# Macaron layer on eight cores: four feature groups of FFN1 with stationary weights, so that h comes out transposed

## The chip, the cores and the metric

The kernel runs as one program on the 8 NeuronCores of one Trainium2 chip; each core has its own rows of the output, and there is no exchange between cores. The metric is the device time of the slowest core in microseconds (us). Engines are named as in the profile: PE is TensorE's matmul, PEld its weight load, DVE is VectorE, ACT ScalarE, POOL GpSimd, SP SyncE.

## The reference

```python
x = x + 0.5 * ffn(layernorm(x))          # FFN1, mixture of 32 experts
x = x + attn(layernorm(x))               # 16 heads of 16, one shared k and v, causal
x = x + 0.5 * ffn(layernorm(x))          # FFN2, the same weights

def ffn(x):                              # x: [1024, 256]
    probs = softmax(x @ gate_weight.T)                   # 32 experts, top 8
    w = top8 / sum(top8)                                 # 4 primary, 4 secondary
    # a secondary whose best similarity to a primary is >= 0.5 gives its weight to that primary
    combine = sum(one_hot(rerouted, 32) * w)             # [1024, 32]
    for each expert e:                                   # all are computed
        g, u = split(x @ gate_up[e].T)                   # 96 features each
        y += (silu(g) * u) @ down[e].T * combine[:, e]
```

B is 4, T 256, C 256, all in float32.

## The kernel before

A core owns 128 tokens (tile OWN) and also computes FFN1 for the other 128 tokens of its sequence (tile OTHER), because attention needs their k and v; FFN2 runs for OWN alone. Every product that must be exact is split: an operand is its high part (`_hi`, a type that TensorE takes at full rate) plus its low part (`_lo`), and a product is hi·hi + hi·lo + lo·hi (`split_product`).

The 32 x 96 features are cut into 6 groups g of 512 (all 32 experts, 16 features each). A weight chunk is [128, 1024]; a group has three, two for gate and up (a = 0, 1) and one for down. 18 chunks come in by DMA once, in the order of `LOADS`. ACT copies each into `w_hi` (step W, L422), then DVE (step WL, L650) or POOL (step WL, L383) subtracts to get `w_lo`.

A unit is a tile and a group: 12 in FFN1 (0 to 11), 6 in FFN2 (12 to 17). A unit goes through these steps:

- GU u a (PE): x stationary, weights moving: six matmuls of 512 columns into one of three gu banks, 256 columns of gate and 256 of up for the tokens of one tile (tokens on partitions). Then ACT's gate (L468 silu, L466 tanh) and DVE's multiply (L664; L661 and L662 for tanh) make `h`, tokens x features.
- CW u (POOL, L294): h times the expert weight of each token, `cw`, broadcast along the features of an expert.
- TR u (PE, L823): four transposes of h into the only tr bank; ACT copies it to `ht_hi` (L422), DVE subtracts for `ht_lo` (L670), and only then may the next TR write the bank.
- DN u (PE): twelve matmuls of 256 columns (ht stationary, down weights moving) that accumulate in the dn bank. XA (DVE, L675) adds the sum to x.

GU u a reuses a gu bank, so it waits for the multiply three GU steps back; h is a ring of `HR` units.

The router (RL, R1a to R1f, R2a, R2b, R2x, R2c to R2g) gives `cw`: RL on PE makes the logits (DVE L572), R1 the top 8, their one-hot (L600) and the weights, R2a and R2b on PE turn the one-hot and look up the similarity, and DVE ends it at L646. LN and XT (L770, transposes of the normalized x) make xt for each of five norms; QV, KT, QT, SC, PT, PV, AT, OW are attention. FL n are dummy bf16 matmuls (`FILLS` gives their number) that keep PE going.

The order is written out by hand: `PE_STEPS`, `ACT_STEPS`, `DVE_STEPS` and `POOL_STEPS` list the steps of each engine, and each engine runs its own list in order, with semaphores between them. SP issues all the DMAs.

## Time and profile before

| | |
|---|---|
| three runs, median (lowest to highest) | 136.81 us (136.78 to 136.94) |
| the profiled execution, its own time | 137.02 us |
| its span, slowest core (all cores) | 135.2 us (134.6 to 135.2) |
| granted clock, every core | 1.000 |
| PE, PEld busy | 122.5 us, 99.2 us |
| DVE, ACT, POOL busy | 81.8, 68.2, 53.8 us |
| DMA | 10.84 MB, nearly all in the first 37 us |

The span runs from the first to the last instruction on the slowest core; 1.8 us of the execution lie around it. FFN1 goes from 11 to about 73 us, attention (with the last of FFN1 in its gaps) to 100, FFN2 to 133. Busy is not the same as useful: a matmul's duration in the rows holds its way through the array, and consecutive ones overlap, so what a step costs is read from start to start.

### The profile page before, as it was taken

To read this page: it belongs to the slowest core of one execution; us is meant where nothing else is said; L and a number is where in the kernel's file an instruction comes from. 1 tells how busy PE (TensorE), PEld (TensorE's weight loads), DVE (VectorE), ACT (ScalarE), POOL (GpSimd) and SP (SyncE) were. 2 spreads that over 40 slices of the span, in tenths; PEclk is the share of its full clock that TensorE was granted. 3 is DMA by queue.
4 is the path that set the end of the run, shared out by engine and by line. 5 is a ranking of instruction groups with operands and counts; after the bars stand their busy time and mean duration, and the time that the engine had idled before them with its cause. 6 is when DMAs were issued, how large, how long until landed. Compare 5 with 4: busy or idle time off the path is not lost.

```text
span 135.2 us, 2439 instructions; the slowest of 8 cores (134.6 to 135.2 us)
## 1 busy us (share of the span) xinstructions
PE 122.5 (91%) x882; PEld 99.2 (73%) x882; DVE 81.8 (60%) x190; ACT 68.2 (50%) x142; POOL 53.8 (40%) x70
## 2 busy tenths in 40 slices
PE   0399888999899999999999899999986999999992
PEld 0238565856799989898898787778735788888991
DVE  0645899899998637636622555386643788333331
ACT  3137795385686186341351997699311832443310
POOL 4331008529994994494130325163101000913300
DMA  5799999999810000000000000000000000000001
GB/s 86 161 336 306 308 343 281 286 379 357 220 66 0 0 5 2 0 0 0 7 0 0 0 0 5 0 0 5 5 0 0 0 2 0 0 7 0 0 0 39
DMA packets 3948, 10.84 MB, mean 80 GB/s; under 512 B 864, under 2 KB 1376, under 8 KB 3936
## 3 DMA queue, kind: packets, MB, share of 16 engines
q1 hardware_dynamic: 3936, 10.69, 26.1%
q8 instruction: 7, 0.11, 0.4%
q14 instruction: 5, 0.04, 0.1%
HBM read 10.55 MB, written 0.13 MB: 79 GB/s over the span
## 4 chain that ended last, share of the span: by engine, by line
PE 76%; DVE 13%; ACT 4%; issue 3%; DMA 2%; POOL 0%; DVEq 0%
PE gu L730 30%; PE dn L730 25%; PE job L730 9%; PE tr L823 6%; DVE w_lo L650 5%; PE job L887 3%; DMA x<-x_in 2%; PE job L770 1%; DVE h L664 1%; ACT L497 1%; ACT L468 1%; DVE cw L646 1%; ACT probs L497 1%; DVE stats L546 1%; PE job L865 1%
## 5 line engine op out<-in xcount | busy, mean ns | idle before, releaser
L294 POOL TENSOR_TENSOR h<-h,cw 128x512 f32<-128x512 f32 x18 | 23.6, 1327 | 33.4 <-DVE h L664 16.6
L730 PE MATMUL gu<-w_hi,xt_hi 128*128 128x512 f32 x72 | 30.2, 420 | 2.4 <-DVE h L664 2.3
L730 PE MATMUL gu<-w_lo,xt_hi 128*128 128x512 f32 x72 | 28.3, 393 | 0.0
L670 DVE TENSOR_TENSOR ht_lo<-tr,ht_hi 128x512 fp32r<-128x512 f32 x18 | 12.4, 690 | 20.0 <-ACT ht_hi L422 20.0
L730 PE MATMUL gu<-w_hi,xt_lo 128*128 128x512 f32 x72 | 22.5, 393 | 0.0
L422 ACT ACTIVATE ht_hi<-tr 128x512 fp32r<-128x512 f32 x18 | 10.8, 599 | 21.1 <-PE tr L823 21.1
L650 DVE TENSOR_TENSOR w_lo<-raw,w_hi 128x1024 fp32r<-128x1024 f32 x13 | 18.7, 1448 | 2.4 <-ACT w_hi L422 2.4
L422 ACT ACTIVATE w_hi<-raw 128x1024 fp32r<-128x1024 f32 x18 | 18.5, 1058 | 0.9 <-DMA raw<-weights 0.9
L730 PE MATMUL dn<-w_hi,ht_hi 128*128 128x256 f32 x72 | 18.8, 296 | 0.0
L730 PEld LDWEIGHTS gu<-w_hi,xt_hi 128*128 128x128 f32 x72 | 13.7, 190 | 5.9 <-DVE w_lo L650 1.9
L730 PE MATMUL dn<-w_lo,ht_hi 128*128 128x256 f32 x72 | 17.7, 278 | 0.0
L383 POOL TENSOR_TENSOR w_lo<-raw,w_hi 128x1024 fp32r<-128x1024 f32 x5 | 13.1, 2632 | 7.4 <-ACT w_hi L422 7.4
L730 PEld LDWEIGHTS gu<-w_hi,xt_lo 128*128 128x128 f32 x72 | 13.5, 188 | 3.1
L730 PEld LDWEIGHTS gu<-w_lo,xt_hi 128*128 128x128 f32 x72 | 13.7, 191 | 2.1
L730 PEld LDWEIGHTS dn<-w_lo,ht_hi 128*128 128x128 f32 x72 | 13.6, 189 | 0.1
L730 PEld LDWEIGHTS dn<-w_hi,ht_hi 128*128 128x128 f32 x72 | 13.5, 188 | 0.2
L730 PE MATMUL dn<-ident_b 128*128 128x512 bf16 x43 | 13.0, 445 | 0.0
L468 ACT ACTIVATE h<-gu 128x256 f32<-128x256 f32 x20 | 7.5, 385 | 7.9 <-PE gu L730 7.8
L730 PE MATMUL dn<-w_hi,ht_lo 128*128 128x256 f32 x72 | 11.4, 280 | 0.0
L823 PE MATMUL tr<-ident,h 128*128 128x128 f32 x72 | 10.9, 274 | 0.3
L468 ACT ACTIVATE h<-gu,rstd 128x256 f32<-128x256 f32 x12 | 5.7, 474 | 8.7 <-PE gu L730 8.7
L823 PEld LDWEIGHTS tr<-ident,h 128*128 128x128 f32 x72 | 8.5, 140 | 2.1 <-issue 0.6
(149 smaller groups left out, 184.8 us busy)
## 6 DMA issues: line engine op xcount, KB each, us to landing
raw<-weights SPq DMA_DIRECT2D x18, 512.0 KB, 14.4
raw_qvk<-qvk_w SPq DMA_DIRECT2D x1, 400.0 KB, 15.1
x<-x_in SPq DMA_DIRECT2D x2, 128.0 KB, 2.7
wo_sb<-wo SPq DMA_DIRECT2D x1, 256.0 KB, 15.7
bo_sb<-bo SPq DMA_DIRECT2D x1, 128.0 KB, 15.7
out_x<-x SPq DMA_DIRECT2D x1, 128.0 KB, 1.7
sim_bd<-sim SPq DMA_DIRECT2D x4, 4.0 KB, 6.6
gate_raw<-gate_t SPq DMA_DIRECT2D x1, 32.0 KB, 6.0
```

What stands on the lines that cost most here:

```text
L294: V.tensor_tensor(mine, mine, cw[:, t, :, None].to_broadcast([P, E, EF]), ALU.mult).then_inc(weighed, 1)
L383: V.tensor_tensor(w_lo[:, c, :], raw[:, c, :], w_hi[:, c, :].bitcast(f32), ALU.subtract)\
L422: return nc.scalar.activation(out_, in_, ACT.Copy, scale=scale)
L468: nc.scalar.activation(mine, gates, ACT.Silu, scale=rstd[:, t:t + 1] if late else 1.0).then_inc(gate_done, 1)
L497: ins = nc.scalar.activation(probs[:, c % 2, a, :], job_bank(step)[:, a * P:(a + 1) * P], ACT.Exp, bias=neg_max[:, t, HB * c + a:HB * c + ...
L546: link(V.bn_stats(stats[:, t, :], x[:, t, :]))
L646: V.tensor_reduce(cw[:, 0:nt, :], prod8.rearrange("p i k e -> p i e k"), AX, ALU.add).then_inc(cw_ready, 1)
L650: V.tensor_tensor(w_lo[:, c, :], raw[:, c, :], w_hi[:, c, :].bitcast(f32), ALU.subtract)\
L670: V.tensor_tensor(ht_lo[:, n % 2, :], tr_bank[:, 0:FC * P], ht_hi[:, n % 2, :].bitcast(f32), ALU.subtract).then_inc(ht_ready, 1)
L730: return nc.tensor.matmul(out_, lhs, rhs, start=start, stop=stop, **kw)
L823: ins = nc.tensor.transpose(tr_bank[:, j * P:(j + 1) * P], h[:, n % HR, j * P:(j + 1) * P], ident[:])
L887: ins = nc.tensor.transpose(dst[:, a * P:(a + 1) * P], probs[:, c % 2, a, :], ident[:])
```

## The change

For groups 0 to 3 of FFN1, the two tiles are done together in eight joint units (tile `BOTH`, n = 0 to 7; group n // 2, half n % 2 of its features). GU n 0 makes the gates and GU n 1 the ups: the weights are stationary in blocks of 128, the moving operand is xt of both tiles (256 columns), so twelve matmuls of 256 columns give [128 feature rows, 2 blocks x 256 tokens]. h thus has features on partitions and needs no TR: ACT copies it to `ht_hi` (step HH), and DVE or POOL subtracts (step HL). The features are laid out so that a block of 128 rows is 32 experts x 4 features.

The expert weight now varies along partitions as well as tokens. CT (PE) transposes `cw` of both tiles, ACT copies it to `cw_t` [32, 256], and CB (PE) multiplies it with a 0/1 matrix `pick_e` [32, 128], which spreads each expert to its four rows, into the tr bank. CW of the joint units reads it there, so it is on DVE, as POOL cannot be given that bank. Groups 4 and 5 of FFN1 (units 8 to 11) and FFN2 keep their form, TR included. Every split product takes w_lo last (GU) and waits for it only there. The host lays the weights out anew, and all four step lists, the dummy counts and the units that use tanh are new.

```diff
-HR = 6
+HR = 8
...
-OWN, OTHER = 0, 1
-
-
-
-PAIRED = 2
-UNITS = [(t, g) for g in range(PAIRED) for t in (OWN, OTHER)] + [(t, g) for t in (OWN, OTHER) for g in range(PAIRED, G)]
+OWN, OTHER, BOTH = 0, 1, 2
+JF = 4
+JOINT = 4
...
+UNITS = [(BOTH, n) for n in range(2 * JOINT)] + [(t, g) for t in (OWN, OTHER) for g in range(JOINT, G)]
...
-TANH_UNITS = [6, 10]
-FILLS = {0: 11, 1: 2, 2: 10, 3: 0, 4: 5, 6: 3, 7: 4, 10: 2, 12: 4, 13: 2, 16: 6, 17: 0}
+TANH_UNITS = [0, 7, 9, 10, 12, 16]
+FILLS = {0: 12, 1: 5, 2: 0, 3: 1, 4: 11, 6: 0, 7: 4, 10: 3, 12: 4, 13: 2, 16: 5, 17: 2}
...
+    XT 0, FL 0, XT 1, GU 0 0, GU 0 1, RL 0, GU 1 0, R2a 0, GU 1 1, GU 2 0, R2b 0 1, R2b 0 0, FL 1, GU 2 1, GU 3 0, GU 3 1,
+    GU 4 0, FL 2, CT 0, FL 3, CB 0, GU 4 1, GU 5 0, GU 5 1, GU 6 0, DN 0, GU 6 1, DN 1, GU 7 0, DN 2, DN 3, GU 7 1, DN 4, GU 8 0,
...
+        def joint(u):
+
+            return UNITS[u][0] == BOTH
+
+        def h_free(eng, u):
+
+            if u >= HR and joint(u - HR):
+                eng.wait_ge(ht_ready, u - HR + 1)
+            elif u >= HR:
+                eng.wait_ge(tr_done, TURNED.index(u - HR) + 1)
...
+            if joint(n):
+                eng.wait_ge(cw_spread, 1)
+                mine = h[:, n % HR, :].rearrange("p (j n) -> p j n", j=2)
+                V.tensor_tensor(mine, mine, tr_bank[:, None, 0:2 * P].to_broadcast([P, 2, 2 * P]), ALU.mult).then_inc(weighed, 1)
+                return
+            mine = h[:, n % HR, :].rearrange("p (j e f) -> p j e f", j=FC, e=E)
+            V.tensor_tensor(mine, mine, cw[:, t, None, :, None].to_broadcast([P, FC, E, JF]), ALU.mult).then_inc(weighed, 1)
+
+        def low_half(eng, V, n):
+
+            eng.wait_ge(ht_hi_ready, n + 1)
+            if n and (n in POOL_LOW) != (n - 1 in POOL_LOW):
+                eng.wait_ge(ht_ready, n)
+            V.tensor_tensor(ht_lo[:, n % 2, :], h[:, n % HR, :], ht_hi[:, n % 2, :].bitcast(f32), ALU.subtract).then_inc(ht_ready, 1)
...
+                link(V.memset(pick_e[:], 1.0))
+                link(V.affine_select(out=pick_e[:], in_=pick_e[:], compare_op=ALU.is_ge, fill=0.0,
+                                     base=0, pattern=[[1, P]], channel_multiplier=-JF))
+                link(V.affine_select(out=pick_e[:], in_=pick_e[:], compare_op=ALU.is_ge, fill=0.0,
+                                     base=JF - 1, pattern=[[-1, P]], channel_multiplier=JF))
...
+                elif name == "CT":
+                    filled(act, step)
+                    copy(cw_t[:], job_bank(step)[0:E, 0:2 * P]).then_inc(drained_sem(step), 1)
...
+                    both = joint(u)
+                    if both and a == 1:
+                        continue
                     act.wait_ge(gu_done, i + 1)
-                    if a == 0 and u >= HR:
-                        act.wait_ge(tr_done, u - HR + 1)
-                    gates = gu_banks[i % GU_BANKS][:, 0:HF]
-                    mine = h[:, u % HR, a * HF:(a + 1) * HF]
+                    if a == 0:
+                        h_free(act, u)
+                    cols = 2 * HF if both else HF
+                    gates = gu_banks[i % GU_BANKS][:, 0:cols]
+                    mine = h[:, u % HR, a * HF:a * HF + cols]
...
+                elif name == "HH":
+                    act.wait_ge(weighed, n + 1)
                     if n >= 2:
                         act.wait_ge(dn_done, n - 1)
-                    copy(ht_hi[:, n % 2, :], tr_bank[:, 0:FC * P]).then_inc(ht_hi_ready, 1)
+                    copy(ht_hi[:, n % 2, :], h[:, n % HR, :]).then_inc(ht_hi_ready, 1)
...
+                    if both and a == 0:
+                        if u not in TANH_UNITS:
+                            continue
+                        dve.wait_ge(gate_done, i + 2)
+                        note(V.scalar_tensor_tensor(mine, mine, 1.0, gu[:, 0:cols], ALU.add, ALU.mult))
+                        continue
                     dve.wait_ge(gate_done, i + 1)
-                    gu = gu_banks[i % GU_BANKS]
-                    mine = h[:, u % HR, a * HF:(a + 1) * HF]
-                    t, g = UNITS[u]
-                    up = gu[:, HF:2 * HF]
+                    if both:
+                        dve.wait_ge(gu_done, i + 1)
+                    up = gu[:, 0:cols] if both else gu[:, HF:2 * HF]
...
+            def split_product(out_, terms, wait_lo=None, start=True, wait_b_lo=None, lo_first=False, **kw):
+
+                hi = [(a_hi, b_hi) for a_hi, _, b_hi, _ in terms]
+                with_b_lo = [(a_hi, b_lo) for a_hi, _, _, b_lo in terms]
+                with_a_lo = [(a_lo, b_hi) for _, a_lo, b_hi, _ in terms]
+                stages = [(hi, None)] + ([(with_a_lo, wait_lo), (with_b_lo, wait_b_lo)] if lo_first else
+                                         [(with_b_lo, wait_b_lo), (with_a_lo, wait_lo)])
+                m = 0
+                for parts, ready in stages:
+                    if ready:
+                        ready()
+                    for lhs, rhs in parts:
+                        ins = mm(out_, lhs, rhs, start and m == 0, m == 3 * len(terms) - 1, **kw)
+                        m += 1
...
+                elif name == "CT":
+                    dst = claim(step)
+                    pe.wait_ge(cw_ready, 1)
+                    for t in (OWN, OTHER):
+                        ins = nc.tensor.transpose(dst[0:E, t * P:(t + 1) * P], cw[:, t, :], ident[:])
+                    ins.then_inc(job_filled, 1)
+                elif name == "CB":
+                    drained(pe, ("CT", 0))
+                    pe.wait_ge(consts_ready, 1)
+                    mm(tr_bank[:, 0:2 * P], pick_e[:], cw_t[:], True, True).then_inc(cw_spread, 1)
                 elif name == "GU":
...
+                    if joint(u):
+                        ins = None
+                        for w, xt in ((w_hi, xt_hi), (w_hi, xt_lo), (w_lo, xt_hi)):
+                            if xt is xt_lo:
+                                low_x_ready()
+                            if w is w_lo:
+                                low_w_ready()
+                            for j in range(2):
+                                for k in range(KC):
+                                    block = gu_w(w, g // 2, g % 2, k)[:, a * HF + j * P:a * HF + (j + 1) * P]
+                                    ins = mm(gu_banks[i % GU_BANKS][:, j * 2 * P:(j + 1) * 2 * P], block, xt[:, :, k, :],
+                                             ins is None, w is w_lo and k == KC - 1, skip_group_check=True)
+                    else:
+                        ins = split_product(gu_banks[i % GU_BANKS][:, 0:HC],
+                                            [(xt_hi[:, t, k], xt_lo[:, t, k], gu_w(w_hi, g, a, k), gu_w(w_lo, g, a, k)) for k in range(KC)],
+                                            wait_lo=low_x_ready, wait_b_lo=low_w_ready, lo_first=True)
                     ins.then_inc(gu_done, 1)
                 elif name == "TR":
...
+                    if joint(n):
+                        for ht, w in ((ht_hi, w_hi), (ht_hi, w_lo), (ht_lo, w_hi)):
+                            if w is w_lo:
+                                low_w_ready()
+                            if ht is ht_lo:
+                                low_h_ready()
+                            for side in (OWN, OTHER):
+                                for j in range(2):
+                                    at = slice(j * 2 * P + side * P, j * 2 * P + (side + 1) * P)
+                                    ins = mm(dn_bank[:, side * C:(side + 1) * C], ht[:, n % 2, at], dn_w(w, g // 2, 2 * (g % 2) + j),
+                                             n == side == j == 0 and ht is ht_hi and w is w_hi, ht is ht_lo and j == 1, skip_group_check=True)
...
-    gate_up = np.asarray(L0_ffn_gate_up_proj).reshape(2, E // 2, 2, G, EF, KC, P).transpose(3, 0, 6, 5, 2, 1, 4).reshape(G, 2, P, CHUNK)
-    down = np.asarray(L0_ffn_down_proj).reshape(E, C, G, EF).transpose(2, 0, 3, 1).reshape(G, FC, P, C)
+    gate_up = np.asarray(L0_ffn_gate_up_proj).reshape(E, 2, G, 2, 2, JF, KC, P).transpose(2, 3, 7, 6, 1, 4, 0, 5).reshape(G, 2, P, CHUNK)
+    down = np.asarray(L0_ffn_down_proj).reshape(E, C, G, FC, JF).transpose(2, 3, 0, 4, 1).reshape(G, FC, P, C)
```

The lists move far more than the diff can tell. Three places:

PE, where the expert weights first come in. The rows of GU are `gu<-`, those of FL `dn<-ident_b`. Before, the last dummies, GU 4 1 and TR 0:

```order
L730 MATMUL dn<-ident_b 128x512 x12
L730 MATMUL gu<-w_hi,xt_hi 128x512
L730 MATMUL gu<-w_lo,xt_hi 128x512
L730 MATMUL gu<-w_hi,xt_hi 128x512
L730 MATMUL gu<-w_lo,xt_hi 128x512
L730 MATMUL gu<-w_hi,xt_lo 128x512 x2
L823 MATMUL tr<-ident,h 128x128 x4
```

After, the last third of GU 4 0, CT, FL 3, CB and GU 4 1:

```order
L793 MATMUL gu<-xt_hi,w_lo 128x256 x4
L876 MATMUL job<-ident,cw 32x128 x2
L793 MATMUL dn<-ident_b 128x512
L793 MATMUL tr<-cw_t,pick_e 128x256
L793 MATMUL gu<-xt_hi,w_hi 128x256 x4
L793 MATMUL gu<-xt_lo,w_hi 128x256 x4
L793 MATMUL gu<-xt_hi,w_lo 128x256 x4
```

Ahead of the first DN, PE now has CT (`cw`), one dummy, CB (`cw_t,pick_e`) and then four GU steps; TR is gone from here, and each GU is three rows of four matmuls.

POOL, from the gate weights to the wqvk split (`w_lo` is a weight split, `h<-h,cw` is CW, `ht_lo` is HL). Before:

```order
L379 TENSOR_TENSOR gate<-gate_raw,gate 128x2x32
L343 MEMSET rank 128x1 x4
L345 AFFINE_SELECT sim_bd<-sim_bd 128x128
L383 TENSOR_TENSOR w_lo<-raw,w_hi 128x1024 x2
L294 TENSOR_TENSOR h<-h,cw 128x512 x4
L383 TENSOR_TENSOR w_lo<-raw,w_hi 128x1024
L391 MEMSET q_rows 128x1024
L294 TENSOR_TENSOR h<-h,cw 128x512 x2
L383 TENSOR_TENSOR w_lo<-raw,w_hi 128x1024 x2
L294 TENSOR_TENSOR h<-h,cw 128x512 x3
L387 TENSOR_TENSOR wqvk_lo<-raw_qvk,wqvk_hi 128x800
```

After:

```order
L411 TENSOR_TENSOR gate<-gate_raw,gate 128x2x32
L415 TENSOR_TENSOR w_lo<-raw,w_hi 128x1024 x3
L370 MEMSET rank 128x1 x4
...
L377 AFFINE_SELECT sim_bd<-sim_bd 128x128
...
L415 TENSOR_TENSOR w_lo<-raw,w_hi 128x1024 x4
L321 TENSOR_TENSOR ht_lo<-h,ht_hi 128x512
L415 TENSOR_TENSOR w_lo<-raw,w_hi 128x1024
L321 TENSOR_TENSOR ht_lo<-h,ht_hi 128x512 x2
L419 TENSOR_TENSOR wqvk_lo<-raw_qvk,wqvk_hi 128x800
L415 TENSOR_TENSOR w_lo<-raw,w_hi 128x1024 x2
```

POOL now splits ten weight chunks instead of five, three of them ahead of its constants, and weighs no unit of FFN1.

PE in FFN2, from TR 12 to TR 13. Before (`tr<-` is TR, `dn<-` DN; the rows begin behind GU 16 0):

```order
L823 MATMUL tr<-ident,h 128x128 x4
L730 MATMUL gu<-w_hi,xt_hi 128x512
L730 MATMUL gu<-w_lo,xt_hi 128x512
L730 MATMUL gu<-w_hi,xt_hi 128x512
L730 MATMUL gu<-w_lo,xt_hi 128x512
L730 MATMUL gu<-w_hi,xt_lo 128x512 x2
L730 MATMUL gu<-w_hi,xt_hi 128x512
L730 MATMUL gu<-w_lo,xt_hi 128x512
L730 MATMUL gu<-w_hi,xt_hi 128x512
L730 MATMUL gu<-w_lo,xt_hi 128x512
L730 MATMUL gu<-w_hi,xt_lo 128x512 x2
L823 MATMUL tr<-ident,h 128x128 x4
```

After (the rows begin behind GU 16 1):

```order
L927 MATMUL tr<-ident,h 128x128 x4
L793 MATMUL gu<-w_hi,xt_hi 128x512 x2
L793 MATMUL gu<-w_hi,xt_lo 128x512 x2
L793 MATMUL gu<-w_lo,xt_hi 128x512 x2
L927 MATMUL tr<-ident,h 128x128 x4
```

Two GU steps stood between TR 12 and TR 13; now one does, and the other is ahead of TR 12.

## Rows read from the trace of the kernel before

**Rows 1.** The page, busy time and costliest groups (busy, mean ns, idle before).

```profile
PE 122.5 (91%) x882; PEld 99.2 (73%) x882; DVE 81.8 (60%) x190; ACT 68.2 (50%) x142; POOL 53.8 (40%) x70
...
L670 DVE TENSOR_TENSOR ht_lo<-tr,ht_hi 128x512 fp32r<-128x512 f32 x18 | 12.4, 690 | 20.0 <-ACT ht_hi L422 20.0
```

**Rows 2.** The chain in order of time: start us, us, what.

```profile
50.21 0.44 PE tr L823 x4
50.65 2.83 PE dn L730 x24
...
53.92 2.77 PE gu L730 x12
...
69.41 0.87 PE job L865 x8
...
73.11 0.82 PE job L730 x5
...
99.08 1.08 PE dn L730 x4
```

**Rows 3.** Timeline of PE, 0 to 70 us: start, us, instructions, idle before.

```profile
5.89 4.90 PE L730 MATMUL dn<-ident_b 128*128 128x512 bf16 x11
...
10.88 0.68 PE L730 MATMUL gu<-w_hi,xt_hi 128*128 128x512 f32 x1
...
17.33 0.47 PE L730 MATMUL gu<-w_hi,xt_hi 128*128 128x512 f32 x1 [0.95 <-DVE h L664]
...
21.53 0.47 PE L730 MATMUL gu<-w_hi,xt_hi 128*128 128x512 f32 x1 [0.58 <-DVE h L664]
...
27.48 2.76 PE L730 MATMUL dn<-ident_b 128*128 128x512 bf16 x12
...
34.24 0.47 PE L730 MATMUL gu<-w_hi,xt_hi 128*128 128x512 f32 x1 [0.76 <-DVE h L664]
```

**Rows 4.** Timeline of ACT, 0 to 40 us.

```profile
11.26 0.39 ACT L422 ACTIVATE xt_hi<-job 128x256 fp32r<-128x256 f32 x1
```

**Rows 5.** Timeline of DVE, 0 to 40 us.

```profile
13.56 0.29 DVE L572 TENSOR_REDUCE logits<-job 128x64 f32<-128x128 f32 x1 [0.33 <-PE job L730]
...
16.02 0.42 DVE L600 TENSOR_TENSOR onehot<-top_f,iota 128x256 bf16<-128x256 f32 x1
...
17.88 0.17 DVE L608 TENSOR_REDUCE total<-expd 128x2 f32<-128x16 f32 x1
...
18.70 2.35 DVE L650 TENSOR_TENSOR w_lo<-raw,w_hi 128x1024 fp32r<-128x1024 f32 x2
...
25.66 0.18 DVE L628 TENSOR_REDUCE best<-cand 128x8 f32<-128x32 f32 x1
...
28.41 1.07 DVE L646 TENSOR_REDUCE cw<-prod 128x64 f32<-128x512 f32 x1
```

**Rows 6.** Timelines of DVE and POOL, 35 to 50 us.

```profile
35.28 1.51 DVE L650 TENSOR_TENSOR w_lo<-raw,w_hi 128x1024 fp32r<-128x1024 f32 x1
...
37.91 2.23 DVE L650 TENSOR_TENSOR w_lo<-raw,w_hi 128x1024 fp32r<-128x1024 f32 x1 [0.25 <-ACT w_hi L422]
...
35.66 3.39 POOL L383 TENSOR_TENSOR w_lo<-raw,w_hi 128x1024 fp32r<-128x1024 f32 x1
...
44.73 4.75 POOL L383 TENSOR_TENSOR w_lo<-raw,w_hi 128x1024 fp32r<-128x1024 f32 x2
```

**Rows 7.** Timeline of DVE, 40 to 76 us.

```profile
61.81 0.42 DVE L675 SCALAR_TENSOR_TENSOR x<-dn,x 128x256 f32<-128x256 f32 x1
...
63.83 0.42 DVE L561 TENSOR_SCALAR xn<-x,mv,rstd 128x256 f32<-128x256 f32 x1 [0.73 <-POOL rstd L370]
...
68.06 0.42 DVE L681 SCALAR_TENSOR_TENSOR q_rows<-job,q_rows 128x256 fp32r<-128x256 f32 x1 [0.60 <-ACT q_rows L422]
```

**Rows 8.** The chain in order of time, the tail of FFN2.

```profile
127.05 0.63 PE tr L823 x4
...
129.19 0.63 PE tr L823 x4
```

135 lines of the change are left out of this document (78 added, 57 removed).

## Prediction

> **What bounds the kernel now.** I read the busy shares first, then the chain that ended last, then each engine's timeline in the stretch that the change rewrites. TensorE is busy 91% of the span [rows 1], and the chain of waits runs through its steps: a TR (four transposes) adds 0.44 us to it, two DN steps take 2.83, two GU steps 2.77 [rows 2]. So from about 34 us on, a step taken off TensorE is worth its start-to-start time, not the longer duration of its instructions. Before 34 us it is otherwise. There TensorE waits three times for VectorE's gate multiply (0.95, 0.58 and 0.76 us, 2.3 in all) and burns 12 dummy matmuls in 2.76 us [rows 3], because VectorE splits weights and works through the router meanwhile. A gain there counts only if VectorE's chain gets shorter too.
>
> **The change, part by part.** All sums are against the profiled execution (137.02 us around a span of 135.2); it stands 0.2 above the median of the runs.
>
> *TensorE's work in FFN1.* Eight of twelve TR go: 8 x 0.44 = -3.5. Sixteen GU steps become twelve matmuls of 256 columns in place of six of 512; a DN step is of just that form, 2.83 / 2 = 1.415 against 2.77 / 2 = 1.385 [rows 2], so 16 x 0.03 = +0.5. CT is two transposes, half a TR (0.22), and CB one f32 product of 256 columns; the nearest row is the output projection, two such in 1.08, so 0.54 [rows 2]: +0.8. Of the dummy matmuls, those ahead of XT 1 rise from 11 to 12 (the next term has that one), and the other twelve ahead of the expert weights become six: 6 x 0.23 [rows 3] = -1.4. Sum -3.6.
>
> *The start: +1.3.* GU 0 0 began at 10.88 [rows 3] with one tile; now it needs xt_hi of both. ScalarE's copy for the second tile ended at 11.26 + 0.39 = 11.65 [rows 4]; one more dummy ahead of it makes it 12.08 (the 11 of now take 4.90 with the drain of the last [rows 3], 0.43 each, which is 512 columns at the lower level, 1.2 GHz), and 0.14 for the signal gives 12.2. I see no bound that could hide this: nothing else stands ready for TensorE. If the clock rises during the extra dummy, 1.1; if not, 1.3.
>
> *The early waits: 3.7 instead of 2.3, +1.4.* I walk the new order with the durations of rows. GU 0 0, GU 0 1, RL 0 and GU 1 0 run from 12.2 to 17.3 (RL 0.8: in the trace one GU, RL and the signal lie between 10.88 and the logits at 13.56 [rows 3, 5]). R2a then needs the first one-hot. In the trace it ended at 16.02 + 0.42, 2.9 after the logits began, with one w_lo (1.14 start to start, as two took 2.35 and one 1.21 of it) between [rows 5]; now a multiply of 512 columns stands there instead (its nearest row is ht_lo, 690 ns [rows 1], less the 0.09 by which consecutive ones overlap: 0.60): 2.3 to 2.5. RL ends at 15.9, the logits begin 0.2 later, so the one-hot is there at 18.6: TensorE waits 1.4. GU 1 1, GU 2 0, R2b (two products of half CB's columns, 0.5) and 5 dummies take it to 23.3. GU 2 1 needs unit 1's multiply; from 18.6 VectorE has ahead of it three w_lo (3 x 1.14), the other one-hot (0.4), R1f (18.70 - 17.88 = 0.8 [rows 5]), one router product and the multiply (0.6 each): 24.4, a wait of 1.1 with the signal. Four more GU end at 30.25. The expert weights: two router reductions, a product and unit 2's multiply from 24.4 to 27.0, then the piece from the `best` row to the end of `cw`, 28.41 + 1.07 - 25.66 = 3.8 [rows 5]: 30.8. CT, the copy (0.4 and the signals) and CB put the next GU at 32.45: waits of 1.2 beside CT, CB and one dummy. Together 3.7. Cheapest case: none of the three, -2.3 instead of +1.4. Dearest: the second rival. Behind the waiting PE queue stands only its own work; ScalarE and VectorE run on.
>
> *Splits on GpSimd* (ten instead of five) cost nothing in this sum, because GU now uses w_lo last and each chunk serves two GU steps; the weight DMAs keep their issues. Here is the weakest place. When GpSimd started a split at 35.66 while VectorE's ran (35.28 to 36.79), it took 3.39 instead of 4.75 / 2 = 2.4: it stood until VectorE was done. When VectorE started one at 37.91, it took 2.23 instead of 1.2: it stood until GpSimd ended at 39.05 [rows 6]. Neither shared; one waited out the other. The Trainium skill's page "SBUF — State Buffer", section "Who interferes with whom", says so: a VectorE instruction with two SBUF inputs contends with a GpSimd instruction that reads SBUF, and the one that comes second blocks in full. By the rows above it agrees here; whether it holds for the router's small products no row shows, and the sum by that rule is the second rival's.
>
> *Weighing and splitting h.* The weighing moves from GpSimd to VectorE, some 0.60 each start to start, with the low halves of units 0 to 4. From DN 0 (about 37.5) to the last own-tile DN I find every low half ready one GU ahead of its DN, so these cost nothing; if this cover goes, each late one costs up to 0.6.
>
> *Late waits: +0.95.* XT 2 needs the last own-tile DN, then x, its statistics and xn: 61.81 to 63.83 + 0.42 in the trace [rows 7], with the signals 2.6. There GU 10 0, TR 9 and GU 10 1 covered it (3.2); now GU 11 1 and TR 10 do (1.385 + 0.44): a wait of 0.75. QT needs q_rows, ready at 68.06 + 0.42 [rows 7]; it began at 69.41 [rows 2], with a GU ahead of it (1.4) where now TR 11 stands (0.44): 68.45, against 68.62 with the signal, 0.2. Least: 0; most: 1.4, if xn is held up by half a microsecond on VectorE.
>
> *Attention: 0, from -1.4 to +0.9.* From 73.11 to 99.08 + 1.08 [rows 2] it lasts 27.05, of which 3.7 are two TR and two DN of FFN1 that filled gaps of the softmax. Now FFN1 is over when it begins, and 24 dummies stand in place of 20. If they lengthen it, 4 x 0.23 = +0.9; behind the first PV there are 9 instead of 15, and if they set the pace there, -1.4. I take the middle, 0: ScalarE's exponentials and copies, which the change leaves, would then set it.
>
> *FFN2: +0.33, from 0 to +0.9.* TR 12 moves behind GU 16 1, so that one GU and a TR (1.8) instead of two GU and a TR lie between TR 12 and TR 13. The single tr bank needs 129.19 - 127.05 = 2.14 from one TR to the next [rows 8]: 0.33 of wait. The tail already runs at that pace, so it is not regained. Router and GU 12 0 change places; TensorE's work is the same. If `cw` is late too, 0.9.
>
> Sum: -3.6 + 1.3 + 1.4 + 0.95 + 0 + 0.33 = +0.4, so 137.4 beside 137.02, and **137.2** beside the median. The transposes are really saved; the waits that come in their place use them up.
>
> **The rivals.**
> *TensorE sets the pace (faster).* If VectorE is ahead of TensorE in the first 33 us, the early waits fall to nothing: 137.2 - 3.7 = 133.5; if they only fall back to the 2.3 of now, 135.8. For it: GU no longer waits for w_lo, and VectorE's splits drop from 13 to 8. Against it: the router's chain is VectorE's own and comes ahead of every gate multiply. It decides whether `cw` is there before GU 4 0 ends (30.25 here). Halfway, 135.0, is its likeliest time.
> *GpSimd's splits block the router (slower).* In the walk the router's first two-input product starts at 27.2 while GpSimd's second late split runs (25.9 to 28.3 at 2.4 each, after ScalarE's copy of that chunk). If small products block as the splits of [rows 6] did, `cw` comes 1.1 later: 138.3. If the split of the next chunk, which can start near 30.2, gets in front of the product that ends the router (due at 30.1), another 2.4: 140.7. Against it: a shift of half a microsecond opens the gap again. It decides when a router product and a split overlap. By the skill's rule cited above this is the time to expect.
> *No change*: the terms cancel, 137.1 to 136.5.
> *The change doing less than it says*: by the order of the instructions 40 of 72 transposes remain, as counted in the sum; on that side nothing is open.
>
> **How the numbers follow.** A measurement of this kernel tells 0.2% (0.27 us) from no change. My forecast, slower by 0.3 to 1.4 us, gets 0.33, the blocked router 0.18, no change 0.15, the faster rival 0.34. That makes faster 0.34, same 0.15, slower 0.51. The range leaves out one in ten on each side: below, the faster rival with all of its waits gone or attention at -1.4 as well; above, the blocked router at its full price. That gives 133.9 to 139.6. The likeliest case alone spans 137.1 to 138.2.
>
> **What would show it.** GU steps at 1.42 us, 40 transposes, CB near 0.5. First GU at 12.2. Idle ahead of R2a, of GU 2 1 and of CT near 1.4, 1.1 and 1.2; `cw` ending at 30.8 (31.9 or later: the blocked router; 29.5 or earlier: the faster rival). SC 0 0 some 3 to 4 us later than 73.1 but with no DN behind it, and the output projection done near 100.2. I am wrong if TensorE's idle time ahead of 33 us is under 2 us, or if attention ends before 99.

## The result and the profile after

The changed kernel took 153.24 us (median; 152.60 to 153.42) beside 136.81, a ratio of 1.124 with an interval of [1.118, 1.129]. The forecast was 137.2 with a range of 133.9 to 139.6, so it missed by 16 us, on the side on which it had 0.51. The executions behind that ratio all had cores at a clock level of 0.81 that is shown below; the four executions of the change in this study without it took 141.6 to 143.6 us, and the two of them in E5 give 1.045 [1.039, 1.052], which is outside the range too.

The spans of the cores (profiled execution of the change) show first that there are two losses:

```profile
core: us from the first to the last instruction, mean granted TensorE clock
core 0: 139.8 us, clock 0.988
core 1: 138.7 us, clock 0.974
...
core 6: 149.7 us, clock 0.823
core 7: 150.8 us, clock 0.810
```

Cores 0 to 5 span 138.7 to 140.1, where the cores of before had 134.6 to 135.2. Cores 6 and 7 are 11 us longer still, with a granted clock of 0.81. Which cores that hits differs from execution to execution, always in the pairs 0-1, 2-3, 4-5, 6-7. Over all 24 executions of the change in this study 20 had such a pair (151.9 to 154.2 us). So 4 to 6 us of the miss belong to the schedule and to clock losses on all cores, about 11 to the level 0.81.

The page's clock line of core 7 (40 slices of 3.8 us, in tenths), then stretches of core 7 and of core 1 (busy us of PE, PEld, DVE, ACT, POOL; granted clock; DMA share; GB/s):

```profile
PEclk9999858888888888888888888888756888888888
```

```profile
core 7: us, PE busy (x) PEld busy (x) DVE busy (x) ACT busy (x) POOL busy (x), PEclk, DMA share, GB/s
14.00:16.00 2.00, 2.00 (x19) 2.00 (x19) 1.02 (x4) 0.83 (x1) 2.00 (x2) 0.94 0.95 272
16.00:18.00 2.00, 0.40 (x3) 0.19 (x2) 1.83 (x8) 1.41 (x3) 1.59 (x8) 0.81 0.98 342
20.00:22.00 2.00, 2.00 (x11) 2.00 (x11) 1.90 (x7) 1.97 (x4) 0.03 (x1) 0.50 0.98 311
24.00:28.00 4.00, 3.77 (x25) 2.93 (x23) 3.83 (x7) 0.89 (x1) 3.69 (x2) 0.81 0.95 295
```

```profile
core 1: us, PE busy (x) PEld busy (x) DVE busy (x) ACT busy (x) POOL busy (x), PEclk, DMA share, GB/s
16.00:18.00 2.00, 0.00 (x0) 0.01 (x1) 1.83 (x9) 1.50 (x3) 1.48 (x10) 1.00 1.06 322
20.00:22.00 2.00, 2.00 (x11) 2.00 (x11) 1.90 (x7) 1.99 (x3) 0.00 (x0) 0.50 0.88 275
24.00:28.00 4.00, 3.54 (x29) 3.30 (x28) 3.76 (x10) 0.45 (x2) 3.31 (x2) 1.00 1.00 349
100.00:104.00 4.00, 2.88 (x9) 1.75 (x9) 1.41 (x5) 0.28 (x1) 0.00 (x0) 0.60 0.00 0
```

Two different things happen. On most cores (all but core 0 early on) the clock falls to 0.50, the lower level of 1.2 GHz, after TensorE stood at 16 to 18 us and again after it stood at 100, and comes back to 1.00. On cores 6 and 7 it goes to 0.81, between the levels 0.50 and 1.00, at 15 us, *before* the wait ahead of R2a. From there to the end it does not return to 1.00, through attention too: it falls to 0.50 behind waits (both cores at 20 to 22 us, core 7 again at 108 to 112) and then comes back to 0.81.

Core 1 has no 0.81, so its steps can be held against the forecast. It is the shortest of the six such cores, and the core of [rows 2] and [rows 3] was the longest of before: its first matmul began at 4.84, there at 5.44, so 0.6 us of each time below is the core's own earlier beginning. TensorE's timeline there (start, us, tile out<-in, count, idle before and who ended it):

```profile
8.70 1.03 PE L793 MATMUL dn<-ident_b 128*128 128x512 bf16 x4
10.51 0.71 PE L793 MATMUL gu<-xt_hi,w_hi 128*128 128x256 f32 x4 [0.57 <-ACT xt_hi L456]
18.02 0.27 PE L864 MATMUL job<-ident_b,onehot 128*128 128x128 bf16 x2 [2.11 <-DVE onehot L646]
20.21 1.05 PE L793 MATMUL gu<-xt_hi,w_hi 128*128 128x256 f32 x4
24.73 0.72 PE L793 MATMUL gu<-xt_hi,w_hi 128*128 128x256 f32 x4 [0.46 <-DVE h L723]
26.24 0.64 PE L793 MATMUL gu<-xt_hi,w_hi 128*128 128x256 f32 x4
27.67 0.64 PE L793 MATMUL gu<-xt_hi,w_hi 128*128 128x256 f32 x4
31.17 0.38 PE L876 MATMUL job<-ident,cw 128*32 128x128 f32 x2 [0.49 <-DVE cw L692]
32.01 0.69 PE L793 MATMUL tr<-cw_t,pick_e 32*128 32x256 f32 x2 [0.25 <-ACT cw_t L456]
...
76.65 0.39 PE L793 MATMUL job<-ident_b,hide 128*128 128x512 bf16 x1
81.20 1.04 PE L1011 MATMUL job<-ident,probs 128*128 128x128 f32 x8
101.14 0.45 PE L1031 MATMUL job<-ident,attn 128*128 128x128 f32 x1 [1.11 <-DVE attn L783]
101.38 1.93 PE L793 MATMUL dn<-wo_sb,attn_t 128*128 128x256 f32 x4
```

A joint step takes 27.67 - 26.24 = 1.43, as forecast. Behind the wait ahead of R2a (2.11) four joint matmuls take 1.05 instead of 0.64. VectorE and GpSimd tell why that wait is 2.1 and not 1.4 (core 1):

```profile
15.16 1.02 DVE L635 TENSOR_SCALAR neg_top<-logits 128x2 f32<-128x2 f32 x1
29.95 1.07 DVE L692 TENSOR_REDUCE cw<-prod 128x64 f32<-128x512 f32 x1
67.77 0.42 DVE L738 SCALAR_TENSOR_TENSOR x<-dn,x 128x256 f32<-128x256 f32 x1 [0.60 <-PE dn L793]
```

```profile
11.39 4.74 POOL L415 TENSOR_TENSOR w_lo<-raw,w_hi 128x1024 fp32r<-128x1024 f32 x2 [0.27 <-ACT w_hi L456]
```

`neg_top` is two numbers per partition and takes 0.17 in the kernel before; here it ends when GpSimd's third split does, at 16.13. `cw` is ready at 31.02 (forecast 30.8), but that is 20.5 us behind GU 0 0 where the forecast had 18.6. The own tile's x comes at 67.77 where it came at 61.81 [rows 7], the first SC matmul 8.88 later (before, by the same two instructions, 11.14 on four cores). From that matmul to the end of the projection it takes 103.31 - 76.65 = 26.66 (26.65 to 26.66 on cores 1 to 5, 26.2 on core 0), where it took 27.2 before, by these two rows of the core of [rows 2]:

```profile
72.95 0.39 PE L730 MATMUL job<-ident_b,hide 128*128 128x512 bf16 x1
98.91 1.23 PE L730 MATMUL dn<-wo_sb,attn_t 128*128 128x256 f32 x4
```

The forecast had 27.05 - 3.7 = 23.35. FFN2 behind it takes 138.7 - 103.31 = 35.4 against 135.2 - 100.16 = 35.0 [rows 2].

### The profile page after: what moved, and what is told of

Its sections match the earlier page's. It is cut to its first block, busy times and chain, and to the rows that moved or that the text cites. A ratio compares the mean times of both kernels' runs of the same rounds, so it can differ in the third digit from the quotient of the medians.

```text
span 150.8 us, 2584 instructions; the slowest of 8 cores (138.7 to 150.8 us)
## 1 busy us (share of the span) xinstructions
PE 137.3 (91%) x950; PEld 115.8 (77%) x950; DVE 86.9 (58%) x196; ACT 68.8 (46%) x135; POOL 49.0 (32%) x65
## 4 chain that ended last, share of the span: by engine, by line
PE 83%; DVE 7%; issue 3%; ACT 3%; DMA 2%; POOL 1%; DVEq 0%; ACTq 0%
PE gu L793 38%; PE dn L793 27%; PE job L793 7%; PE tr L927 3%; PE tr L793 3%; PE job L1011 2%; DMA x<-x_in 2%; PE job L839 1%; ACT probs L543 1%; PE job L989 1%; DVE x L738 1%; POOL rstd L402 1%; ACT p_hi L456 1%; DVE neg_top L635 1%; DVE stats L592 1%
## 5 line engine op out<-in xcount | busy, mean ns | idle before, releaser
L415 POOL TENSOR_TENSOR w_lo<-raw,w_hi 128x1024 fp32r<-128x1024 f32 x10 | 24.5, 2468 | 7.3 <-ACT w_hi L456 7.3
L793 PE MATMUL gu<-w_hi,xt_hi 128*128 128x512 f32 x40 | 14.4, 445 | 0.0
L793 PE MATMUL gu<-w_lo,xt_hi 128*128 128x512 f32 x40 | 13.9, 433 | 0.0
L793 PE MATMUL gu<-xt_hi,w_hi 128*128 128x256 f32 x64 | 11.9, 314 | 0.8 <-ACT xt_hi L456 0.6
L793 PE MATMUL gu<-xt_lo,w_hi 128*128 128x256 f32 x64 | 11.8, 314 | 0.0
L793 PE MATMUL gu<-xt_hi,w_lo 128*128 128x256 f32 x64 | 11.6, 309 | 0.0
L793 PEld LDWEIGHTS dn<-w_hi,ht_lo 128*128 128x128 f32 x72 | 11.2, 220 | 0.0
L793 PEld LDWEIGHTS gu<-xt_hi,w_lo 128*128 128x128 f32 x64 | 10.3, 226 | 0.0
L793 PEld LDWEIGHTS gu<-xt_lo,w_hi 128*128 128x128 f32 x64 | 10.3, 226 | 0.0
L314 POOL TENSOR_TENSOR h<-h,cw 128x512 f32<-128x512 f32 x2 | 2.2, 1100 | 24.5 <-DVE h L721 22.7
```

Of the source, the lines that this page charges most:

```text
L314: V.tensor_tensor(mine, mine, cw[:, t, None, :, None].to_broadcast([P, FC, E, JF]), ALU.mult).then_inc(weighed, 1)
L415: V.tensor_tensor(w_lo[:, c, :], raw[:, c, :], w_hi[:, c, :].bitcast(f32), ALU.subtract)\
L793: return nc.tensor.matmul(out_, lhs, rhs, start=start, stop=stop, **kw)
```

## The experiments

Eighteen experiments ran, in five sets on three chips (the chip of the result is not on record); the kernel before ran beside each set. Since the level 0.81 comes in some executions only, the table counts the executions in which a core's mean clock is 0.85 or less. (E4's one is the least certain: falls to 0.50 lower its mean clock too, and no trace shows that execution.)

| set, chip | before | the change | variants |
|---|---|---|---|
| result | 0 of 4 | 6 of 6 | |
| E1 to E4, first chip | 1 of 13 | | E1 1 of 5, E2 0 of 10, E3 0 of 4, E4 1 of 6 |
| E5 to E8, second chip | 0 of 7 | E5 4 of 6 | E6 5 of 6, E7 4 of 5, E8 1 of 4 |
| E9 to E12, third chip | 0 of 13 | E10 2 of 4 | E9 2 of 4, E11 3 of 4, E12 0 of 10 |
| E13 to E16, third chip | 3 of 16 | E16 8 of 8 | E13 4 of 6, E14 1 of 6, E15 0 of 12 |
| E17, E18, first chip | 0 of 9 | | E17 0 of 5, E18 0 of 5 |

### What sets the time to the end of attention

**E8, three GU steps of the other tile ahead of the own tile's last DN, in the kernel before.**

```diff
-GU 9 1, DN 6, TR 8, DN 7, GU 10 0, TR 9, GU 10 1, XT 2, GU 11 0, QV 0,
+GU 9 1, DN 6, TR 8, GU 10 0, GU 10 1, GU 11 0, DN 7, TR 9, XT 2, QV 0,
```

> The kernel before, with three GU steps of the other tile (GU 10 0, GU 10 1, GU 11 0; 3 x 1.385 = 4.15 us) moved ahead of the own tile's last DN; the same instructions, the old form of matmul. Theory C: x after that DN at 66.0 instead of 61.81; from there to the end of the projection 35 to 36.8 instead of 38.35, so the end comes 1.5 to 2.7 later, time 138.3 to 139.6. Rival T (TensorE's work sets the pace wherever it stands): 34.2 from x to the end of the projection, time 136.8 to 137.3.

143.95 us, ratio 1.049 [1.042, 1.056]. On core 0, x came at 65.17 and the projection ended at 104.73, 39.56 later, where it was 38.3 on that core before: 4.15 us of work left the stretch, and it got longer. Theory T falls. Theory C is right that moving the work ahead loses time; its own numbers (35 to 36.8, and an end 1.5 to 2.7 later) are missed too, as the end came 5.2 later than on that core before. This is why (core 0, PE):

```profile
68.41 0.41 PE L749 MATMUL job<-ident,xn 128*128 128x128 f32 x2 [2.84 <-DVE xn L540]
...
72.85 1.05 PE L709 MATMUL gu<-w_hi,xt_lo 128*128 128x512 f32 x2
```

The steps taken away had covered the wait for xn. Uncovered, it is 2.84 us; the clock then falls (0.62 and 0.53 in the two stretches from 70 to 74), and two matmuls take 1.05 instead of 0.62. So E8 shows that the work covered waits, but not how much of it was hidden.

**E7, two joint groups, and the rest in the order of before.**

```diff
-JOINT = 4
+JOINT = 2
...
+... GU 6 0, DN 0, GU 6 1, DN 1, GU 7 0, DN 2, DN 3, TR 4, GU 7 1, GU 8 0, TR 5, DN 4, DN 5, ...
```

From GU 7 1 on, PE's list is that of the kernel before; the lists of the other engines and the dummy counts move with it.

> Two feature groups with the weights stationary instead of four; the own tile's other four groups and then the other tile's four follow in the order of the kernel before, as its attention and FFN2; nine dummies ahead of R2a. Theory C (the chain from the own tile's last DN through its norm, QV, QT and the softmax sets the time to the end of attention; the change lost because it put 7.5 us of the other tile's FFN1, which had hidden there, ahead of that DN): x after that DN at 62.3 to 63.3 (61.81 before, 67.8 with the change: GU 4 1 starts 2.7 later than before, four TR of 0.44 are saved), the projection ends at 100.7 to 101.7, clock 1.00, time 137.6 to 138.6. Rival D (attention is longer for another reason, such as the order of ScalarE's or VectorE's steps in the first 40 us): attention from x to the projection's end other than 38.3 by over a microsecond, or time above 139.

154.53 us, and 144.67 in the one execution without the 0.81. From x to the projection's end it took 38.4 on each of four cores, as before and as theory C said (core 0):

```profile
68.20 0.42 DVE L716 SCALAR_TENSOR_TENSOR x<-dn,x 128x256 f32<-128x256 f32 x1
105.37 1.23 PE L771 MATMUL dn<-wo_sb,attn_t 128*128 128x256 f32 x4
```

But x came at 67.6 to 69.0 on them, not at 62.3 to 63.3: my lists put VectorE's splits too late, and TensorE waited 3.6 us for w_lo between 30 and 70 us:

```profile
PE gu L771 <- DVE w_lo L674: 3.6, 4, 2.3
```

So this is no version to keep, but it shows what was asked: give the stretch its 12.5 us of FFN1 back, and it is 38.4; take 7.4 of them away, as the change does, and it is 35.5 (103.31 - 67.77). There 7.4 us of TensorE's work are worth 2.9.

**E4, nine dummies less ahead of PT 0 0.**

```diff
-FILLS = {0: 12, 1: 5, 2: 0, 3: 1, 4: 11,
+FILLS = {0: 12, 1: 5, 2: 0, 3: 1, 4: 2,
```

> The change with FL 4, the dummies ahead of PT 0 0, cut from 11 to 2 (9 x 0.23 = 2.1 us less on TensorE). Theory L (from SC 0 0 on, the chain through the maxima, the exponentials and the copies sets attention, and work of TensorE taken out of it or put into it hides): PT 0 0 comes within 0.3 us of where it was after SC 0 0 (4.4 us), attention lasts 26 to 26.8 us from SC 0 0 to the end of the output projection, undisturbed spans 138.5 to 140.1. Rival D (the dummies delay PT 0 0): PT 0 0 1.5 to 2 us earlier, attention 24.5 to 25, undisturbed spans 136.8 to 138.2.

PT 0 0 came 3.03 behind the first SC instead of 4.55, as rival D said and theory L did not. Yet on cores 0, 3 and 7 the projection ended 26.34 to 26.36 behind it, where the change has 26.2 to 26.66: 2.1 us of TensorE's work taken out bought 0.3 at most, as theory L said. The five other cores paid for it. Core 1:

```profile
core 1: us, PE busy (x) PEld busy (x) DVE busy (x) ACT busy (x) POOL busy (x), PEclk, DMA share, GB/s
80.00:82.00 2.00, 0.71 (x5) 0.53 (x6) 1.01 (x2) 1.37 (x5) 1.70 (x6) 0.76 0.00 0
82.00:84.00 2.00, 2.00 (x8) 1.38 (x9) 0.00 (x0) 1.71 (x4) 1.62 (x2) 0.50 0.01 4
92.00:94.00 2.00, 2.00 (x9) 1.18 (x7) 0.35 (x1) 1.19 (x4) 0.77 (x1) 0.50 0.00 0
```

Behind the stretch at 0.71 of 2.00 the clock was 0.50 for twelve microseconds on this core, and the time 150.69. The dummies ahead of PT 0 0 are no filling: without nine of them the clock falls on five cores of eight.

### The falls to 0.50

**E3, nine dummies ahead of R2a.**

```diff
-GU 1 0, R2a 0, GU 1 1,
+GU 1 0, FL 2, R2a 0, GU 1 1,
-2: 0,
+2: 9,
```

> The change with nine dummy matmuls ahead of R2a, 9 x 0.23 = 2.1 us in the wait of 2.1 us. Theory W (the drop of the granted clock to 0.50 between about 19 and 22.6 us follows from that wait): it is gone, four joint matmuls take 0.64 instead of 1.05 there, and the undisturbed cores span 137.3 to 138.6 instead of 138.7 to 140.1; the level 0.81 stays on pairs of cores, time 150.5 to 152. Rival: the wait is the cause of the level 0.81 too: all cores near 1.00 until 100 us, time 138.5 to 139.5. Rival: neither, then both drops stay and the time is 152 to 153.5.

143.54 us, and the clock was 1.00 on all eight cores from 14 to 28 us: theory W holds for the clock. Its spans do not: 138.3 to 141.0 did not fall to 137.3 to 138.6. The microsecond and a half came back as a wait for ScalarE's w_hi ahead of GU 2 1 (1.20 where core 1 had 0.46) and as a longer one for `cw` (1.0 for 0.5), and on cores 2 and 5, the longest, the clock fell behind the latter instead (0.68 and 0.66 from 34 to 38 us). Core 1:

```profile
24.24 0.71 PE L793 MATMUL gu<-xt_hi,w_hi 128*128 128x256 f32 x4 [1.20 <-ACT w_hi L456]
31.18 0.38 PE L876 MATMUL job<-ident,cw 128*32 128x128 f32 x2 [1.02 <-DVE cw L692]
```

CT came at 31.18 where the change has 31.17: the router's chain, not TensorE, sets the pace up to `cw`.

**E6, that, and six dummies at the end of attention.**

```diff
-FL 13, PV 1 1, PT 1 3, PV 1 2, AT 0, PV 1 3, AT 1,
+FL 13, PV 1 1, PT 1 3, FL 5, PV 1 2, AT 0, PV 1 3, FL 8, AT 1,
```

> The change with nine dummies ahead of R2a as before, and six more in the waits at the end of attention: two ahead of PV 1 2, four ahead of AT 1 (6 x 0.23 = 1.4 us). Theory W (the granted clock falls to 0.50 behind a wait of TensorE of about a microsecond and more there, 100 to 107 us): no core falls there, the output projection takes 1.08 again instead of 1.74 to 1.93, the mean clock is 1.00 on all or nearly all cores, spans 137.5 to 139, time 139 to 140.5. Rival: the fall comes all the same, or the dummies delay AT 1 by what the clock gives back: spans 138.5 to 141, time 141 to 144.

151.9 us, as five of six executions had a pair at 0.83. On the cores without it the clock stayed at 1.00 from 92 to 112 us, and the projection ended 25.85 behind the first SC on each of four cores instead of 26.2 to 26.66: that is what the second fall costs, 0.8 at most. So the fall is gone and the dummies do not eat what the clock gives back, against both rivals. But theory W's time is missed: the one execution without a pair took 142.72, not 139 to 140.5, since the clock still fell at other places (on core 1 of the trace to 0.57 from 34 to 38 us). The cores at 1.00 from end to end had spans of 137.3 to 139.7.

### The level 0.81

**E1 and E9, the joint steps in the old form.**

```diff
-for j in range(2):
-    for k in range(KC):
-        block = gu_w(w, g // 2, g % 2, k)[:, a * HF + j * P:a * HF + (j + 1) * P]
-        ins = mm(gu_banks[i % GU_BANKS][:, j * 2 * P:(j + 1) * 2 * P], block, xt[:, :, k, :], ...)
+for k in range(KC):
+    ins = mm(gu_banks[i % GU_BANKS][:, 0:HC], xt[:, OWN, k, :], gu_w(w, g // 2, g % 2, k), ...)
```

The joint steps then hold the product of one tile and leave out the other's.

> Part left wrong: the sixteen joint GU steps compute x of one tile against 512 weight columns (six matmuls of 512 columns, x stationary, the form of the kernel before) in place of twelve of 256 columns with the weights stationary; the output is not the reference's. Order, waits and everything behind the steps are those of the change. Theory F (the form of the matmuls in the joint steps, with a fresh 128x128 weight load ahead of each 256 columns, is what sends pairs of cores to a granted clock of 0.81): every core at 0.95 or more in every run, spans 138 to 139.5, time 139.5 to 141.5. Rival S (the new order, with its start, its waits and its density on all eight cores, does it whatever the form): two to six cores at 0.80 to 0.83 with spans of 149 to 152, time 152 to 153. Both theories leave the drop to 0.50 behind the wait ahead of R2a.

> The change with its sixteen joint GU steps in the old form once more (x of one tile stationary, 512 columns of weights; the output is not the reference's for that reason), now on one chip beside the change itself and two more. On one chip the level 0.81 came in 1 run of 5 of this kernel and in none or one of two variants of the change; on another chip in 13 of 17 runs of three kernels with joint steps, but in 0 of 7 of the kernel before and 1 of 4 of a variant of it. Theory F (the joint form brings it, on chips that are prone to it): if the change shows it here in most runs, this kernel shows it in at most one or two of its runs. Rival S (the order and the density of the first 15 us bring it, whatever the form): as often here as with the change.

E1: 142.07 us, one execution of five with a pair. That seemed to speak for theory F, but the same chip showed the level as rarely with E3 and E4, which have the joint form. E9 beside the change on one chip: two of four each, where the kernel before had none of 13. So the level needs no joint form, and theory F falls; whether the form adds to how often it comes, eight executions cannot tell.

**E2 and E12, the kernel before with every GU matmul in two halves.**

```diff
+for s in range(2):
+    ins = mm(gu_banks[i % GU_BANKS][:, s * HF:(s + 1) * HF], lhs, rhs[:, s * HF:(s + 1) * HF], ...)
```

> The kernel before, with each GU matmul of 512 columns written as two of 256 that load the same x block again; output unchanged. Theory F: the doubled weight loads alone bring 0.80 to 0.83 on some pairs of cores, time 146 to 150. Theory F2 (the load itself doesn't matter, but which side is stationary: weights loaded, x streamed): all cores at 1.00, GU steps 1.42 instead of 1.385, 36 of them, +1.1, time 137.5 to 138.2. Rival S: as F2.

> The kernel before with every GU matmul as two of 256 columns, so twice the weight loads; 137.8 to 138.3 and 1.00 on every core in ten runs on the first chip. Theory F-load (it is the number of weight loads that brings 0.81): on a chip that shows it with the change, pairs of cores at 0.80 to 0.84 in half of the runs or more. Theory F-side (weights stationary, x streamed) and rival S: no core below 0.99, 137.8 to 138.3.

138.09 (1.006 [1.004, 1.009]) and 137.98, no pair in 20 executions, ten of them on the chip where the change beside them had two of four. The weight loads alone are not it. Their price was as forecast: about 1 us for 36 steps.

**E5 and E10, the change again, and E11, its first eight joint steps in the old form.**

> The change once more, unaltered, beside the three kernels below. In its own six runs two to six cores stood at 0.80 to 0.83, while the three variants of it that ran since (old form, covered wait, fewer dummies) had such cores in one run of five, none of four and one of six. Theory P (the level 0.81 is a state of chip and moment that comes with any kernel now and then, the kernel before included, 1 run in 13): at most one or two of its runs have such cores, the others take 141 to 143.5. Rival K (the change itself brings it): nearly every run 152 to 154.

> The change, unaltered, as the measure for the other three of this chip. On a prone chip four runs in six or more have cores at 0.80 to 0.83 (time 152 to 154), on another chip one run or none (141.5 to 143.5).

> The change with its first eight joint GU steps (units 0 to 3, up to 31 us) in the old form and the other eight (units 4 to 7, 32.6 to 49 us) as they are; the output is not the reference's, since units 0 to 3 hold one tile's product in place of both. Theory F: the level 0.81 comes as often as with the change, but begins only in the dense stretch behind 32.6 us. Rival S: it begins at 15 to 16 us or not at all. Rival N (chance of the chip, independent of both): no more often than in the kernel before.

152.57, 148.15 (two executions of four on either side) and 152.99 us. Theory P falls on the second chip (4 of 6 beside 0 of 7 before): the change does bring the level, but how often depends on the chip. E11, whose first eight joint steps again hold one tile's product only, had three of four with the old form in the whole of the first 31 us, which is again no support for F; where the level began there is open, as the profiled execution had none.

**E13, a gap in TensorE's work; E14, the first three splits off GpSimd; E15, the kernel before without gaps; E16, the change beside them.**

```diff
E13 +if (u, a) == (1, 0):
E13 +    pe.wait_ge(w_by_pool, 3)
E14 -POOL: GW, WL 0, WL 1, WL 2, CONST, ATC,
E14 +POOL: GW, CONST, ATC,
E14 -DVE: XT 1, GU 0 0, RL 0, ... R1d 0, WL 3,
E14 +DVE: XT 1, WL 0, GU 0 0, WL 1, RL 0, ... R1d 0, WL 2, WL 3,
E15 -GU 1 0, GU 1 1, ... GU 2 1, ... FL 1, FL 2,
E15 +GU 1 0, FL 2, GU 1 1, ... FL 3, GU 2 1, ... FL 1,
```

> The change, with GU 1 0 held until GpSimd's third split is done (16.1 us): TensorE idles from about 14.3 to 16.2 instead of from 16.1 to 18.2, so its unbroken work from 10.5 us on is 3.8 us long instead of 5.6. Theory A (that unbroken work, on all eight cores at once, starts the level 0.81): runs with cores at 0.80 to 0.84 become rare, at most one in five, where the change shows them in half or more. Theory B (GpSimd's splits beside it): as often as with the change, beginning at 15 to 16 us. On undisturbed cores the wait ahead of R2a falls to 0.5 and the spans stay at 138.5 to 140.5.

> The change, with the first three splits of w_lo on VectorE instead of GpSimd (ahead of and behind GU 0 0's multiply, and behind the first one-hot); GpSimd builds its constants first and is idle until 22 us. Theory B: no core at 0.80 to 0.84 or at most one run in five. Theory A: as often as with the change. Theory K (the negated maxima, 1.02 us instead of 0.17, stood until GpSimd's third split ended): they take 0.17 to 0.2 here; rival: they take about 1 us with any work of GpSimd or none.

> The kernel before, with six of its dummies moved into its two early waits (four ahead of GU 1 1, two ahead of GU 2 1), so that TensorE works without a break from 10.9 to beyond 27 us. Theory A: runs with cores at 0.80 to 0.84 appear in a third of the runs or more, time then 148 to 152. Theory B, or that it takes both: none or one run, time 136.6 to 137.4.

> The change, unaltered, as the measure for the other three of this chip: half of its runs or more with cores at 0.80 to 0.83 on a prone chip, none or one elsewhere; the others 141.5 to 143.6.

This is the set that tells. The change: 152.99 us, the level in 8 of 8. With the splits on VectorE: 144.33, 1 of 6. If both had the same chance, a table this uneven would come up about 3 times in 1000 (about 13 in 1000 with the earlier set on that chip, 10 of 12 beside 1 of 6). The gap did not help (153.59, 4 of 6), and in E13 the clock left 1.00 while TensorE stood (core 0):

```profile
core 0: us, PE busy (x) PEld busy (x) DVE busy (x) ACT busy (x) POOL busy (x), PEclk, DMA share, GB/s
14.00:15.00 1.00, 0.58 (x6) 0.46 (x5) 0.29 (x1) 0.05 (x1) 1.00 (x1) 1.00 0.99 315
15.00:16.00 1.00, 0.00 (x0) 0.00 (x0) 0.95 (x3) 0.00 (x0) 1.00 (x1) 0.95 0.97 315
16.00:17.00 1.00, 0.65 (x5) 0.68 (x6) 0.83 (x7) 0.70 (x3) 0.73 (x6) 0.81 1.13 311
```

In these rows TensorE and ScalarE are idle from 15 to 16 us, GpSimd is at 1.00, and VectorE at 0.95, most of it `neg_top` standing. In all five traces that show the level from early on (the change, E5, E6, E13, E16) it begins between 15 and 16.5 us, where GpSimd's third split runs or has just ended. That is also 4 to 6 us behind the core's first GU in each of them, so the moment alone does not tell the splits from TensorE's first stretch. E15, TensorE without a break but without those splits: 137.12, ratio 1.000 [0.997, 1.002], none in 12. Theory A falls as a cause by itself. Theory B is supported, not shown: moving the splits also moved VectorE's work and TensorE's waits (0.31 more ahead of GU 0 0's last third, 1.45 ahead of R2a and 2.15 ahead of GU 2 1, on cores 0 and 1), and the kernel before, which has none of these splits, showed the level in 3 of 16 in this set, E8 in 1 of 4. E14 settles theory K as well: `neg_top` without GpSimd beside it takes 0.17, not 1.02 (core 1):

```profile
17.32 0.17 DVE L635 TENSOR_SCALAR neg_top<-logits 128x2 f32<-128x2 f32 x1
```

**E17, GpSimd's work alone in the kernel before; E18, the change freed of both clock losses.**

```diff
E17 -LNp 0, LNp 1, ATC, GW, CONST, WL 5,
E17 +LNp 0, LNp 1, ATC, GW, WX 0, WX 1, WX 2, CONST, WL 5,
E17 +elif name == "WX":
E17 +    pool.wait_ge(w_hi_ready, n + 1)
E17 +    link(V.tensor_tensor(q_rows[:]..., w_hi[:, CHUNK_OF[n], :]..., w_hi[:, CHUNK_OF[0], :]..., ALU.subtract))
E18 -FILLS = {0: 12, 1: 5, 2: 0, 3: 1, 4: 11, 6: 0,
E18 +FILLS = {0: 12, 1: 13, 2: 6, 3: 1, 4: 11, 5: 2, 8: 4, 6: 0,
```

E18 has the lists of E14, with FL 2, FL 5 and FL 8 where E6 has them.

> The kernel before, with three subtractions of 128x1024 on GpSimd from about 8.8 to 16 us ahead of its constants, into a buffer that is filled later, so that their results are used by nothing; the output is unchanged. Theory B (GpSimd's splits beside the first GU steps bring the level 0.81): cores at 0.80 to 0.84 in half of the runs or more on a prone chip, beginning at 15 to 16 us, time there 150 to 153. Theory B2 (it takes them and the rest of the change together): no more often than in the kernel before. In either case the negated maxima wait for GpSimd (1 to 2 us instead of 0.17) and the undisturbed cores span 0.5 to 2 us more than before.

> The change with its first three splits on VectorE, and dummies in its waits: six ahead of R2a, eight more ahead of GU 2 1, two ahead of PV 1 2, four ahead of AT 1 (20 x 0.23 us, all in waits measured at 1.5, 2.1, 0.45 and 1.1 us). Theory: the clock is 1.00 on all cores in most runs, and what is left is schedule, spans of 137.3 to 139.5 (the undisturbed cores of the run with both covers had 137.3 to 139), time 139 to 141, still slower than before by 1.5 to 3%. Rival (all of the loss is the clock's): spans 134.5 to 136, time 136.5 to 137.5.

E17: 142.32 us, 1.039 [1.037, 1.041], the level in none of 5. It ran on the first chip, which shows the level rarely with any kernel, and TensorE stood there while the third split ran (until 20.4 us on core 2), so whether the splits beside TensorE's work are enough stays open. What it shows is their other price: `neg_top` took 1.66, a split of VectorE 3.24 instead of 1.22, and TensorE waited 3.8 us for a multiply (core 2). The spans, 137.7 to 140.7, are 3 to 6 us above before, not the 0.5 to 2 expected; GpSimd's constants come later here too and the clock falls on seven cores before 26 us, so not all of it is VectorE standing for GpSimd.

```profile
14.15 1.66 DVE L592 TENSOR_SCALAR neg_top<-logits 128x2 f32<-128x2 f32 x1
...
16.06 3.24 DVE L653 TENSOR_TENSOR w_lo<-raw,w_hi 128x1024 fp32r<-128x1024 f32 x1
```

E18: 142.75 us, 1.041 [1.039, 1.044], above the 139 to 141 expected. The clock is 0.997 or more on six cores (spans 138.4 to 139.1 in the profiled execution); the other two had a fall at 34 to 38 us (0.57) and 141. The rival falls: cores without a clock loss are still some 4 us longer than before, which is schedule (VectorE's three splits among it). Attention takes 25.85 on core 0, from the first SC at 77.40, free of the fall:

```profile
102.02 1.23 PE L793 MATMUL dn<-wo_sb,attn_t 128*128 128x256 f32 x4
```

No version of this study beats the kernel before.

## Why the prediction was wrong

**TensorE's work in FFN1 (-3.6): right.** GU 1.43, forty transposes, a CB that costs about half a microsecond. The transposes were saved.

**The start (+1.3): too dear.** GU 0 0 came at 10.51 on core 1 and 11.93 on core 0 instead of 12.2. From the core's first matmul that is 5.67 and 6.57, where the core of [rows 3] had 10.88 - 5.44 = 5.44: +0.2 and +1.1 instead of +1.3. Core 1's last four dummies took 1.03, 0.23 each after the first, so the clock had risen before them, which the sum had allowed for the extra dummy alone.

**The early waits (3.7): the sum about right, its parts not.** On core 1 they are 2.11, 0.46, 0.49 and 0.25, 3.3 in all; on core 0 they are 2.10, 1.21 and 1.01 ahead of the same three steps. R2a's was 0.7 longer than forecast. The blocked router, the second rival, is what did it, but at 15.2 us, on `neg_top`, not at 27.2 on the products, which ran free. The prediction had the mechanism in [rows 6] and did not walk the first 16 us with it, where GpSimd splits without a pause. The Trainium skill's page "SBUF — State Buffer", section "Who interferes with whom", counts tensor_scalar among the operations that can take the port pair shared with GpSimd; the 1.02 against 0.17 agrees.

**What a wait costs TensorE's clock: no term.** The two steps behind R2a's wait, GU 1 1 and GU 2 0, took 22.58 - 18.14 = 4.4 instead of 2.85 on core 1, so the wait of 2.1 cost 3.7. E3 shows that covering it keeps the clock, and that the router then takes the gain back. From GU 0 0 to GU 4 1 core 1 took 32.64 - 10.51 = 22.1, where the walk has 32.45 - 12.2 = 20.25.

**Late waits (+0.95): right,** 0.80 ahead of XT 2 and 0.30 ahead of QT. **The first SC: right by luck.** 76.65 is 3.7 later than the same instruction on the core of [rows 2], and the forecast was 3 to 4. But 0.6 of that is core 1's earlier beginning (4.3 from the first matmul), and a start cheaper by 1.1 stands against early steps dearer by 1.9.

**Attention (0, from -1.4 to +0.9): the step that failed on every core.** It was forecast to shrink by the 3.7 us of FFN1 that leave it. It shrank from 27.2 to 26.66, so it is 3.3 longer than forecast; 0.8 of that is the clock's second fall (E6), 2.5 is the chain itself. The error stands in the first paragraph, "from about 34 us on, a step taken off TensorE is worth its start-to-start time". The term says that ScalarE's exponentials and copies set this stretch, and still takes 3.7 us of TensorE's work off its length. Behind the own tile's last DN the norm, QV, QT, the maxima, exponentials and copies follow each other, and TensorE's work is what fills their waits. The joint steps carry both tiles, so the own tile's DN comes later and 7.4 us of the other tile's FFN1 (four GU, three TR and four DN, 12.5 us, down to one GU, two TR and two DN, 5.1) move from behind it, where they are half hidden (the stretch from x to the projection's end is 2.9 shorter without them, 3.7 without the clock's fall as well), to ahead of it, where they count in full. E8 makes such a move in the old kernel and loses, E7 undoes it and gets 38.4 back, E4 takes work out and gains 0.3 at most.

**FFN2 (+0.33): right,** 35.4 against 35.0.

**The level 0.81: not foreseen, 11 of the 16 us.** The prediction costed the ten splits on GpSimd at nothing. With the first three on VectorE the level came in 1 of 6 executions, beside 8 of 8 (E14). Whether those splits bring it alone, together with TensorE's work, or through what else moved with them was not separated, as E17 met a chip that rarely shows it: the cause of the level stays open. Why a pair of cores goes and the next does not is not known either.

**The faster rival, TensorE sets the pace,** did not come: its condition, `cw` before GU 4 0 ends, was missed by half a microsecond on core 1: `cw` at 31.02, the step's last matmuls at 30.05 + 4 x 0.12 = 30.5.

## What to carry to other kernels

Before costing a step that is saved or moved, mark the last instruction that a long chain of small operations hangs on: work of another stream behind it is partly hidden in the chain's waits, the same work ahead of it is not, and merging two streams moves it. Count a wait of TensorE with what follows it at the lower clock, and dummies in such waits as load-bearing. When work goes to GpSimd, look for what else runs in those microseconds, on VectorE's port and on the clock, and measure on more than one chip.

## What the runs showed of the hardware

- A third clock level, 0.81, on pairs of cores, from 15 or 16 us to the end of the program but for falls to 0.50, attention with its small matmuls included; spans of the change grow by 10 to 13 us. The kernel before shows it in 4 of 62 executions though TensorE is busy 91% of its span. The Trainium skill's page "TensorE: Matmul & The Clock Gate", Part 1, knows a peak-current limiter that takes a whole die to 13/16 (0.8125) of the clock: the level agrees, the extent does not, as here cores 6 and 7 go and 4 and 5 of the same die keep coming back to 1.00.
- How often it comes differs by chip: with the change or a variant that keeps its early splits in 2 of 15 executions on one, 13 of 17 and 19 of 26 on two others.
- A wait of the same length does not always bring the fall to 0.50: core 0 of the change stood 2.10 us ahead of R2a and kept 1.00, cores 1 to 5 stood 2.04 to 2.12 and fell.
- Loading the same weights twice, for 256 columns each instead of once for 512, costs 0.03 us for six matmuls (E2).
